# Conditional residual stack on one core: the last layer's tokens as a stacked high and low stationary operand, two passes instead of three

## Chip, cores and metric

One Trainium2 chip, one of its cores. The metric is device time in microseconds of one launch, the median of several runs: 1297.83 us for the kernel before (three runs, 1297.15 to 1298.43).

## What is computed

The reference takes x (64 batches of 64 tokens with 256 features) and a conditioning vector of 8 numbers for each batch, and adds four layers to x one after the other. The change touches the last one alone:

```python
def _L3_cond_ref(x, y, weight, mask, bias):
    masked_w = weight * mask[None, :, :]
    w_bot = jnp.einsum('bg,got->bot', y, masked_w)
    return jnp.einsum('bnt,bot->bno', x, w_bot) + bias
x = x + _L0_cond_ref(...)      # base product and eight low-rank experts
x = x + _L1_cond_ref(...)      # top-2 of 8 experts and a shared one
x = x + _L2_cond_ref(...)      # top-1 of 8 experts
x = x + _L3_cond_ref(x, cond_8, L3_cond_weight, L3_cond_mask, L3_cond_bias)
```

In the last layer each of the 64 batches has a 256 x 256 matrix of its own, a sum over 8 masked matrices weighted by the batch's conditioning vector. The kernel builds these matrices (with the identity added, for the residual) and multiplies the batch's tokens by them.

## The kernel before, in words

Every product is done on TensorE in a narrow fp32 format with the operands split in two: a high part, rounded by a ScalarE copy, and a low part, the rest, made by a subtraction. `split3` (L599 to L603) issues three matmuls for a product: low weights with high x (L601), high weights with low x (L602), high with high (L603). In the last layer the tokens are the stationary operand (64 columns, one batch, 128 features) and the batch's matrix is the moving one (256 columns).

`layer3` (L1109) runs on all engines at once, each with its own in-order program. Work is cut in 4 groups of 16 batches (g), each of 8 pairs of batches (p = 0 to 7), 32 pairs in all; a tile is 4 batches, two pairs. For each group the matrices of the next one are built at the same time, in 16 blocks of columns (m = 0 to 15): four of them at the group's start (p = 0), two with each of the pairs p = 1 to 6, none at p = 7 (`pair_of`, L1135). For group 0 the first blocks are built before the layer, and the last group builds nothing.

- TensorE (L1169 to L1200): a pair is 2 batches x 2 feature halves x 3 matmuls of 256 columns into one of four banks of PSUM, interleaved with the build matmuls of `build_columns` (L620, L624; 8 or 12 small ones for each quarter of a pair). Ahead of a pair it waits for the tile's low part (L1182, tiles made two ahead of use in two buffers), for the output of the pair four before (L1183, `s_o`), and ahead of each batch for the low part of the block four before (L1188, `s_blo`), whose bank the new block overwrites.
- ScalarE (L1203 to L1223): for each pair the high parts of the blocks just built (`hi`, L1211), and in even pairs the high part of the next tile (`tile_hi`, L1206).
- GpSimd (L1228 to L1231): nothing but the low part of each tile (`tile_lo`, L1151) once ScalarE has made the high part.
- VectorE (L1240 to L1254): for each pair first the low parts of its blocks (`lo`, L1237), then the output: bank plus bias into a staging buffer (L1251, 64 partitions).
- SyncE (L1257 to L1271): stores each pair as it is staged.

The order of the work is the order in which each engine's program is written; semaphores count what other engines have done. Staging has two buffers for the first three groups (`gel`), and one for each pair in the last group (`parts`).

Of the kernel before, what the change touches and what calls it, by code (L numbers as in the profile page):

```python
# [1 line left out]

# [5 lines left out]
ALU = mybir.AluOpType  # L19
ACT = mybir.ActivationFunctionType  # L20
AX_X = mybir.AxisListType.X
F32 = mybir.dt.float32
# [4 lines left out]
ds = bass.ds  # L27

P = 128
NB, TOK, D = 64, 64, 256  # L30
NE = 8
KD = D // P
BLK = 4
BT = BLK * TOK
CH = 2 * BT
# [34 lines left out]
def wait(eng, sem, value):  # L70

    if not isinstance(value, int) or value > 0:
        eng.wait_ge(sem, value)
# [525 lines left out]
def split3(mm, out, w_hi, w_lo, x_hi, x_lo, start, stop, **kw):  # L599

    mm(out, w_lo, x_hi, start=start, stop=False, **kw)  # L601
    mm(out, w_hi, x_lo, start=False, stop=False, **kw)  # L602
    return mm(out, w_hi, x_hi, start=False, stop=stop, **kw)  # L603
# [24 lines left out]
def wbot(mem, g):  # L628

    if g % 2:  # L630
        return mem["wodd"][:, :, :, :]
    return mem["xhl"][:, :, :, :].rearrange("p b k t -> p (b k t)").rearrange(
        "p (b h o) -> p b h o", b=GB, h=2)
# [6 lines left out]
def mixed(mem, g, m, h):  # L640

    return wbot(mem, g)[:, :, h, ds(m * PB * SL, PB * SL)]
# [466 lines left out]
def layer3(nc, sem, mem, banks, s_b, bias3, out_tok):  # L1109

    xg, acc, gel, bias3_b = (mem[k] for k in ("xg", "acc", "gel", "bias3_b"))  # L1120
    ps_b, ps_o = banks[0:4], banks[4:8]

    s_xhi = sem("s_xhi_3")
    s_xlo0 = sem("s_xlo0_3")
    s_xlo = sem("s_xlo_3")
    s_bhi = sem("s_bhi")
    s_blo = sem("s_blo")
    s_p = sem("s_p")
    s_bias3 = sem("s_bias3")
    s_o = sem("s_o")  # L1130
    s_out = [sem(f"s_out_{u}") for u in range(2)]
    s_out_last = sem("s_out_last")
    before_last = (NG - 1) * GB // 2

    def pair_of(g, p):  # L1135

        if g + 1 == NG:
            ms = ()
        elif p == 0:
            ms = range(4)  # L1140
        else:
            ms = range(2 * p + 2, min(2 * p + 4, NBK))
        return 8 * g + p, 4 * g + p // 2, ms

    def tokens(ap):
        return ap.rearrange("p k (b t) -> p k b t", b=BLK)

    def tile_lo(eng, tile, u, done):

        eng.wait_ge(s_xhi, tile + 1)  # L1150
        eng.tensor_tensor(tokens(xg[:, u, KD:, :]), acc[:, ds(tile * BLK, BLK), :, :]  # L1151
                          .rearrange("p b k t -> p k b t"),
                          tokens(xg[:, u, 0:KD, :].bitcast(F32)), ALU.subtract).then_inc(done, 1)

    def staged(pair):

        if isinstance(pair, int) and pair >= before_last:
            at = (pair - before_last) * 2 * CH
            ap = mem["parts"][0:TOK, at:at + 2 * CH].bitcast(F32)
        else:  # L1160
            ap = gel[0:TOK, pair % 2, :]
        return ap.rearrange("p (b o) -> p b o", b=2)

    with nc.Block() as block:
        @block.tensor
        def _(pe):
            mm = nc.tensor.matmul

            for g in range(NG):  # L1169
                for p in range(GB // 2):  # L1170
                    pair, tile, ms = pair_of(g, p)
                    q, u = p % 4, tile % 2
                    if p == 0:
                        if g > 0:
                            for m in ms:
                                pe.wait_ge(s_blo, g * NBK + m - 3)
                                build_columns(mm, mem, g + 1, m, ps_b[m], range(PB)).then_inc(s_b, 1)
                        ms = ()
                        wait(pe, s_blo, NBK * g)
                    if p % 2 == 0:  # L1180

                        pe.wait_ge(s_xlo if tile else s_xlo0, max(tile, 1))  # L1182
                    wait(pe, s_o, pair - 3)  # L1183
                    for b in range(2):
                        at = ((q % 2) * 2 + b) * TOK
                        w = [wbot(mem, g)[:, 2 * p + b, h, :] for h in range(2)]
                        if ms:
                            pe.wait_ge(s_blo, g * NBK + ms[b] - 3)  # L1188
                        for k in range(KD):
                            m = split3(mm, ps_o[q][0:TOK, b * D:(b + 1) * D],  # L1190
                                       xg[:, u, k, at:at + TOK], xg[:, u, KD + k, at:at + TOK],
                                       w[0][:, k * D:(k + 1) * D], w[1][:, k * D:(k + 1) * D],
                                       start=k == 0, stop=k == KD - 1)
                            if b == 1 and k == KD - 1:
                                m.then_inc(s_p, 1)
                            if ms:
                                c = build_columns(mm, mem, g + 1, ms[b], ps_b[ms[b] % 4],
                                                  range(k * PB // KD, (k + 1) * PB // KD))
                        if ms:
                            c.then_inc(s_b, 1)  # L1200

        @block.scalar
        def _(se):  # L1203
            def tile_hi(tile, u):
                wait(se, s_p, 2 * tile - 2)
                se.activation(tokens(xg[:, u, 0:KD, :]), acc[:, ds(tile * BLK, BLK), :, :]  # L1206
                              .rearrange("p b k t -> p k b t"), ACT.Copy).then_inc(s_xhi, 1)

            def hi(g, m, e):
                se.wait_ge(s_b, (g - 1) * NBK + m + 1)  # L1210
                se.activation(mixed(mem, g, m, 0), built(ps_b[e]), ACT.Copy).then_inc(s_bhi, 1)  # L1211

            tile_hi(0, 0)

            for g in range(NG):
                for p in range(GB // 2):
                    _, tile, ms = pair_of(g, p)
                    if p == 0:
                        wait(se, s_p, 8 * g)
                    for m in ms:  # L1220
                        hi(g + 1, m, m % 4)
                    if p % 2 == 0 and tile + 1 < NB // BLK:
                        tile_hi(tile + 1, (tile + 1) % 2)  # L1223

        @block.gpsimd
        def _(pool):

            tile_lo(pool, 1, 1, s_xlo)  # L1228
            with pool.Fori(1, NB // BLK // 2) as i:
                for u in range(2):  # L1230
                    tile_lo(pool, 2 * i + u, u, s_xlo)  # L1231

        @block.vector
        def _(dve):
            def lo(g, m, e):
                dve.wait_ge(s_bhi, (g - 1) * NBK + m + 1)
                nc.vector.tensor_tensor(mixed(mem, g, m, 1), built(ps_b[e]), mixed(mem, g, m, 0).bitcast(F32),  # L1237
                                        ALU.subtract).then_inc(s_blo, 1)

            tile_lo(nc.vector, 0, 0, s_xlo0)  # L1240
            for g in range(NG):
                for p in range(GB // 2):
                    pair, _, ms = pair_of(g, p)
                    for m in ms:
                        lo(g + 1, m, m % 4)
                    if pair == 0:
                        dve.wait_ge(s_bias3, 16)
                    dve.wait_ge(s_p, pair + 1)
                    if g < NG - 1:
                        wait(dve, s_out[p % 2], 16 * (pair // 2))  # L1250
                    nc.vector.tensor_tensor(  # L1251
                        staged(pair),
                        ps_o[p % 4][0:TOK, :].rearrange("p (b o) -> p b o", b=2),
                        bias3_b[0:TOK, :].unsqueeze(1).broadcast_to([TOK, 2, D]), ALU.add).then_inc(s_o, 1)  # L1254

        @block.sync
        def _(sp):  # L1257
            sp.dma_start(bias3_b[:, :], bias3).then_inc(s_bias3, 16)

            def store(pair, src, done):  # L1260
                sp.wait_ge(s_o, pair + 1)
                sp.dma_start(out_tok[ds(pair * 2, 2), :, :].rearrange("b t o -> t b o"), src).then_inc(done, 16)

            with sp.Fori(0, before_last // 2) as i:
                for u in range(2):
                    store(2 * i + u, staged(u), s_out[u])
            for pair in range(before_last, NB // 2):
                store(pair, staged(pair), s_out_last)
            for u in range(2):
                sp.wait_ge(s_out[u], 16 * (before_last // 2))  # L1270
            sp.wait_ge(s_out_last, 16 * (NB // 2 - before_last))  # L1271
# [70 lines left out]
```

## Time and profile before

| | |
|---|---|
| median of three runs | 1297.83 us |
| lowest, highest run | 1297.15, 1298.43 us |
| span of the profiled execution, first to last instruction | 1296.7 us (its own launch time is not listed apart) |
| TensorE matmul busy | 1264.9 us, 98% |
| VectorE, ScalarE, GpSimd busy | 1009.0, 794.6, 448.0 us |
| mean granted TensorE clock | 0.994 of full |
| last layer: first token matmul | 1214.34 us |
| last layer: end of the last VectorE output | 1293.82 us |

The span leaves out what lies around the instructions, here about 1.1 us against the median. Busy times are sums over an engine's instructions; the length of a matmul is modelled, and successive ones overlap, so that the distance between their starts (the pitch) is what a stream of them costs. A clock of 1.00 is full speed.

### The profile page before, as it was taken

The page shows a single profiled execution, that of the slowest core. Times are in us where ns is not written, and L with a number is a line of the kernel's source. Part 1 is how long each engine was busy: PE and PEld are TensorE (multiplying, and loading weights), DVE is VectorE, ACT ScalarE, POOL GpSimd, SP SyncE. Part 2 cuts the span into 40 slices and gives each one's busy share as a digit, 9 for nine tenths or more (in the row PEclk, how much of TensorE's full clock was granted, in tenths as well). Part 3 has the DMA queues.
Part 4 walks back from the last instruction along what each step waited for, and adds up shares of the span by engine and source line. Part 5 has one row for each costly group of instructions (what it writes and reads, how often), then busy time and mean ns, then how long its engine had stood idle before and what let it go on. Part 6 is the DMA issues. An engine that isn't in the chain of part 4 may idle for free. (4 is left out here: it accounts for less than half of the span.)

```text
span 1296.7 us, 34122 instructions
## 1 busy us (share of the span) xinstructions
PE 1264.9 (98%) x11428; PEld 1250.9 (96%) x11428; DVE 1009.0 (78%) x1437; ACT 794.6 (61%) x1241; POOL 448.0 (35%) x622
## 2 busy tenths in 40 slices
PE   7999999999999999999999999999998999999898
PEld 6999999999999999999999999999998999999787
DVE  7778888777777777787777777777776898888575
ACT  3566666666665666666666666666565877777353
POOL 5434224200033223332233223332332466666222
PEclk9999999999999999999999999999999999999899
DMA  5121111100455555555555555555554355553022
GB/s 158 44 99 34 42 56 32 44 4 0 171 181 184 187 179 192 176 188 178 186 183 180 191 175 192 178 186 181 183 186 148 124 179 178 168 187 122 22 51 66
DMA packets 44428, 175.60 MB, mean 135 GB/s; under 512 B 7008, under 2 KB 15456, under 8 KB 44384
## 3 DMA queue, kind: packets, MB, share of 16 engines
q1 hardware_dynamic: 44384, 175.02, 40.3%
q8 instruction: 27, 0.44, 0.1%
q14 instruction: 17, 0.14, 0.0%
HBM read 166.60 MB, written 4.19 MB: 132 GB/s over the span
## 5 line engine op out<-in xcount | busy, mean ns | idle before, releaser
L601 PE MATMUL bank<-xg,whl 128*128 128x256 f32 x1568 | 443.4, 283 | 2.6 <-POOL xg L784 1.9
L602 PE MATMUL bank<-xg,whl 128*128 128x256 f32 x1568 | 441.3, 281 | 0.0
L603 PE MATMUL bank<-xg,whl 128*128 128x256 f32 x1568 | 441.0, 281 | 0.0
L942 ACT ACTIVATE whl<-raw 128x1024 fp32r<-128x1024 f32 x257 | 272.4, 1060 | 192.6 <-PE bank L603 191.4
L1017 DVE TENSOR_TENSOR whl<-raw,whl 128x1024 fp32r<-128x1024 f32 x257 | 322.3, 1254 | 86.8 <-ACT whl L942 86.1
L601 PE MATMUL bank<-ahl,whl 128*128 128x256 f32 x1072 | 303.4, 283 | 5.4 <-DVE ahl L1085 2.9
L603 PE MATMUL bank<-ahl,whl 128*128 128x256 f32 x1072 | 303.1, 283 | 0.0
L602 PE MATMUL bank<-ahl,whl 128*128 128x256 f32 x1072 | 302.5, 282 | 0.0
L601 PEld LDWEIGHTS bank<-xg,whl 128*128 128x128 f32 x1568 | 296.1, 189 | 5.0 <-issue 4.8
L602 PEld LDWEIGHTS bank<-xg,whl 128*128 128x128 f32 x1568 | 295.7, 189 | 0.0
L603 PEld LDWEIGHTS bank<-xg,whl 128*128 128x128 f32 x1568 | 295.1, 188 | 0.0
L809 POOL TENSOR_TENSOR acc<-acc,y 128x128 f32 x240 | 162.7, 678 | 287.5 <-DVE y L1043 224.1
L1073 DVE TENSOR_TENSOR bank<-bank,gel 128x512 f32<-128x512 f32 x216 | 151.0, 699 | 122.9 <-PE bank L603 115.9
L978 ACT ACTIVATE gel<-bank 128x512 f32<-128x512 f32 x216 | 129.3, 599 | 163.2 <-PE bank L603 163.2
L601 PEld LDWEIGHTS bank<-ahl,whl 128*128 128x128 f32 x1072 | 203.5, 190 | 7.1 <-DVE ahl L1085 4.0
L603 PEld LDWEIGHTS bank<-ahl,whl 128*128 128x128 f32 x1072 | 203.9, 190 | 0.0
L602 PEld LDWEIGHTS bank<-ahl,whl 128*128 128x128 f32 x1072 | 203.5, 190 | 0.0
L795 POOL CAST xg<-xhl 128x256 fp32r x152 | 96.6, 649 | 305.0 <-PE bank L603 284.8
L1023 DVE TENSOR_TENSOR whl<-raw,whl 128x512 fp32r<-128x512 f32 x258 | 196.6, 762 | 0.0
L1085 DVE TENSOR_TENSOR ahl<-bank,ahl 128x512 fp32r<-128x512 f32 x260 | 177.4, 682 | 2.7 <-ACT ahl L993 2.7
L601 PE MATMUL bank<-xhl,whl 128*128 (+1 forms) x608 | 173.8, 286 | 5.3 <-PEq L242 2.6
L602 PE MATMUL bank<-xhl,whl 128*128 (+1 forms) x608 | 172.8, 284 | 0.0
(129 smaller groups left out, 1694.2 us busy)
## 6 DMA issues: line engine op xcount, KB each, us to landing
raw<-in_w SPq DMA_DIRECT2D x200, 768.0 KB, 4.3
acc<-in_x SPq DMA_DIRECT2D x8, 512.0 KB, 3.6
parts<-stage SPq DMA_DIRECT2D x96, 32.0 KB, 1.8
out<-gel SPq DMA_DIRECT2D x24, 128.0 KB, 2.4
stage<-in_weight SPq DMA_DIRECT2D x8, 256.0 KB, 2.9
stage<-in_mask SPq DMA_DIRECT2D x8, 256.0 KB, 3.1
parts<-last SPq DMA_DIRECT2D x32, 32.0 KB, 1.8
out<-parts SPq DMA_DIRECT2D x8, 128.0 KB, 2.4
```

Source lines behind the costliest of these rows:

```text
L601: mm(out, w_lo, x_hi, start=start, stop=False, **kw)
L602: mm(out, w_hi, x_lo, start=False, stop=False, **kw)
L603: return mm(out, w_hi, x_hi, start=False, stop=stop, **kw)
L795: pool.tensor_copy(xg[:, u, :, j * TOK:(j + 1) * TOK], xhl[:, ds(batch, 1), :, :].rearrange("p b k t -> p (b k) t"))\
L809: pool.tensor_tensor(a, a, y[:, j * KD * TOK:(j + 1) * KD * TOK], ALU.add).then_inc(s_add, 1)
L942: se.activation(whl[:, p, 0, 0:GU], raw[:, s % RAWS, 0:GU], ACT.Copy).then_inc(s_whi, 1)
L978: se.activation(gel[:, p, :], ps_gate[p][:, :], ACT.Gelu_apprx_tanh).then_inc(s_gel, 1)
L1017: nc.vector.tensor_tensor(whl[:, p, 1, 0:GU], raw[:, s % RAWS, 0:GU], whl[:, p, 0, 0:GU].bitcast(F32), ALU.subtract).then_inc(s_wlo, 1)
L1023: nc.vector.tensor_tensor(whl[:, p, 1, GU:], raw[:, s % RAWS, GU:], whl[:, p, 0, GU:].bitcast(F32), ALU.subtract).then_inc(s_dlo, 1)
L1073: nc.vector.tensor_tensor(act1[:, :], ps_up[p][:, :], gel[:, p, :], ALU.mult).then_inc(s_act, 1)
L1085: nc.vector.tensor_tensor(ahl[:, p, 1, :], act1[:, :], ahl[:, p, 0, :].bitcast(F32), ALU.subtract).then_inc(s_alo, 1)
```

## The change

Each tile keeps, for each batch and feature half, the 64 tokens' high part and low part side by side, so that the two make one stationary operand of 128 columns. It is multiplied with the low weights and with the high weights. PSUM rows 0 to 63 then hold what the high tokens give, rows 64 to 127 what the low tokens give (the product of low with low, left out before, is now in it). The output is the sum of both halves and the bias: ScalarE copies the upper rows to SBUF (`upper_out`), GpSimd adds the bias to them (`with_bias`), VectorE adds the lower rows of the bank. In the last group VectorE adds the bias itself for the odd pairs. The high and the low part of a tile are made in two instructions each.

```diff
@@ -1130,6 +1119,11 @@
     s_o = sem("s_o")
     s_out = [sem(f"s_out_{u}") for u in range(2)]
     s_out_last = sem("s_out_last")
+    s_up3 = sem("s_up3")
+    s_low3 = sem("s_low3")
+    s_self = sem("s_self")
+    xs = xg[:, :, :, :].rearrange("p u c t -> p u (c t)").rearrange(
+        "p u (k b h t) -> p u k b h t", k=KD, b=BLK, h=2)
     before_last = (NG - 1) * GB // 2
 
     def pair_of(g, p):
@@ -1148,18 +1142,28 @@
     def tile_lo(eng, tile, u, done):
 
         eng.wait_ge(s_xhi, tile + 1)
-        eng.tensor_tensor(tokens(xg[:, u, KD:, :]), acc[:, ds(tile * BLK, BLK), :, :]
-                          .rearrange("p b k t -> p k b t"),
-                          tokens(xg[:, u, 0:KD, :].bitcast(F32)), ALU.subtract).then_inc(done, 1)
-
-    def staged(pair):
+        for k in range(KD):
+            m = eng.tensor_tensor(xs[:, u, k, :, 1, :], acc[:, ds(tile * BLK, BLK), k, :],
+                                  xs[:, u, k, :, 0, :].bitcast(F32), ALU.subtract)
+        m.then_inc(done, 1)
+
+    def half(pair, rows):
 
         if isinstance(pair, int) and pair >= before_last:
             at = (pair - before_last) * 2 * CH
-            ap = mem["parts"][0:TOK, at:at + 2 * CH].bitcast(F32)
+            ap = mem["parts"][rows, at:at + 2 * CH].bitcast(F32)
         else:
-            ap = gel[0:TOK, pair % 2, :]
+            ap = gel[rows, pair % 2, :]
         return ap.rearrange("p (b o) -> p b o", b=2)
+
+    def staged(pair):
+        return half(pair, slice(0, TOK))
+
+    def upper(pair):
+        return half(pair, slice(TOK, P))
+
+    def bias_rows():
+        return bias3_b[TOK:, :].unsqueeze(1).broadcast_to([TOK, 2, D])
 
     with nc.Block() as block:
         @block.tensor
@@ -1182,15 +1186,15 @@
                         pe.wait_ge(s_xlo if tile else s_xlo0, max(tile, 1))
                     wait(pe, s_o, pair - 3)
                     for b in range(2):
-                        at = ((q % 2) * 2 + b) * TOK
+                        at = (q % 2) * 2 + b
                         w = [wbot(mem, g)[:, 2 * p + b, h, :] for h in range(2)]
                         if ms:
                             pe.wait_ge(s_blo, g * NBK + ms[b] - 3)
                         for k in range(KD):
-                            m = split3(mm, ps_o[q][0:TOK, b * D:(b + 1) * D],
-                                       xg[:, u, k, at:at + TOK], xg[:, u, KD + k, at:at + TOK],
-                                       w[0][:, k * D:(k + 1) * D], w[1][:, k * D:(k + 1) * D],
-                                       start=k == 0, stop=k == KD - 1)
+                            x = xs[:, u, k, at, :, :].rearrange("p h t -> p (h t)")
+                            for h in (1, 0):
+                                m = mm(ps_o[q][:, b * D:(b + 1) * D], x, w[h][:, k * D:(k + 1) * D],
+                                       start=k == 0 and h == 1, stop=k == KD - 1 and h == 0)
                             if b == 1 and k == KD - 1:
                                 m.then_inc(s_p, 1)
                             if ms:
@@ -1203,8 +1207,17 @@
         def _(se):
             def tile_hi(tile, u):
                 wait(se, s_p, 2 * tile - 2)
-                se.activation(tokens(xg[:, u, 0:KD, :]), acc[:, ds(tile * BLK, BLK), :, :]
-                              .rearrange("p b k t -> p k b t"), ACT.Copy).then_inc(s_xhi, 1)
+                for k in range(KD):
+                    m = se.activation(xs[:, u, k, :, 0, :], acc[:, ds(tile * BLK, BLK), k, :], ACT.Copy)
+                m.then_inc(s_xhi, 1)
+
+            def upper_out(pair):
+
+                se.wait_ge(s_p, pair + 1)
+                if pair < before_last:
+                    wait(se, s_o, pair - 1)
+                se.activation(upper(pair), ps_o[pair % 4][TOK:, :].rearrange("p (b o) -> p b o", b=2),
+                              ACT.Copy).then_inc(s_up3, 1)
 
             def hi(g, m, e):
                 se.wait_ge(s_b, (g - 1) * NBK + m + 1)
@@ -1214,21 +1227,40 @@
 
             for g in range(NG):
                 for p in range(GB // 2):
-                    _, tile, ms = pair_of(g, p)
+                    pair, tile, ms = pair_of(g, p)
                     if p == 0:
                         wait(se, s_p, 8 * g)
                     for m in ms:
                         hi(g + 1, m, m % 4)
                     if p % 2 == 0 and tile + 1 < NB // BLK:
                         tile_hi(tile + 1, (tile + 1) % 2)
+                    upper_out(pair)
 
         @block.gpsimd
         def _(pool):
 
+            def with_bias(pair, u, tiles):
+
+                pool.wait_ge(s_xlo, tiles)
+                pool.wait_ge(s_up3, pair + 1)
+                at = pair if isinstance(pair, int) else u
+                pool.tensor_tensor(upper(at), upper(at), bias_rows(), ALU.add).then_inc(s_low3, 1)
+
             tile_lo(pool, 1, 1, s_xlo)
-            with pool.Fori(1, NB // BLK // 2) as i:
+            pool.wait_ge(s_bias3, 16)
+            with pool.Fori(0, before_last // 4) as i:
                 for u in range(2):
-                    tile_lo(pool, 2 * i + u, u, s_xlo)
+                    pair, tile = 4 * i + 2 * u, 2 * i + u + 2
+                    with_bias(pair, 0, tile - 1)
+                    pool.wait_ge(s_low3, pair + 1)
+                    tile_lo(pool, tile, u, s_xlo)
+                    with_bias(pair + 1, 1, tile)
+            for pair in range(before_last, NB // 2, 2):
+                tile = min(pair // 2 + 2, NB // BLK - 1)
+                if pair // 2 + 2 == tile:
+                    pool.wait_ge(s_low3, before_last + (pair - before_last) // 2)
+                    tile_lo(pool, tile, tile % 2, s_xlo)
+                with_bias(pair, 0, tile)
 
         @block.vector
         def _(dve):
@@ -1243,15 +1275,19 @@
                     pair, _, ms = pair_of(g, p)
                     for m in ms:
                         lo(g + 1, m, m % 4)
-                    if pair == 0:
-                        dve.wait_ge(s_bias3, 16)
-                    dve.wait_ge(s_p, pair + 1)
+                    by_self = pair >= before_last and pair % 2 == 1
+                    if by_self:
+                        dve.wait_ge(s_up3, pair + 1)
+                        nc.vector.tensor_tensor(upper(pair), upper(pair), bias_rows(), ALU.add).then_inc(s_self, 1)
+                        dve.wait_ge(s_self, (pair - before_last) // 2 + 1)
+                    else:
+                        dve.wait_ge(s_low3, pair + 1 if pair < before_last else (pair + before_last) // 2 + 1)
                     if g < NG - 1:
                         wait(dve, s_out[p % 2], 16 * (pair // 2))
                     nc.vector.tensor_tensor(
                         staged(pair),
                         ps_o[p % 4][0:TOK, :].rearrange("p (b o) -> p b o", b=2),
-                        bias3_b[0:TOK, :].unsqueeze(1).broadcast_to([TOK, 2, D]), ALU.add).then_inc(s_o, 1)
+                        upper(pair), ALU.add).then_inc(s_o, 1)
 
         @block.sync
         def _(sp):
```

## Rows read from the trace of the kernel before

**Rows 1.** The page, part 1, busy time, share of span, instructions by engine.

```profile
PE 1264.9 (98%) x11428; PEld 1250.9 (96%) x11428; DVE 1009.0 (78%) x1437; ACT 794.6 (61%) x1241; POOL 448.0 (35%) x622
```

**Rows 2.** Timeline of PE at the layer's start: start, us, engine, line, instruction.

```profile
1214.34 0.48 PE L601 MATMUL bank<-xhl,xg 128*64 128x256 f32 x1 [3.52 <-DVE xg L1151]
...
1217.61 0.65 PE L620 MATMUL bank<-ysel,parts 128*128 128x64 bf16 x8
...
1218.54 0.41 PE L603 MATMUL bank<-xhl,xg 128*64 128x256 f32 x1
1218.76 0.65 PE L620 MATMUL bank<-ysel,parts 128*128 128x64 bf16 x8
```

**Rows 3.** The same timeline some microseconds later, one quarter of a pair.

```profile
1226.77 0.41 PE L620 MATMUL bank<-ysel,parts 128*128 128x64 bf16 x8
...
1227.40 0.41 PE L620 MATMUL bank<-ysel,parts 128*128 128x64 bf16 x8
```

**Rows 4.** Timeline, VectorE, two outputs in the last group.

```profile
1283.34 0.68 DVE L1251 TENSOR_TENSOR parts<-bank,bias_b 64x512 f32<-64x512 f32 x1 [1.77 <-PE bank L603]
...
1284.74 0.68 DVE L1251 TENSOR_TENSOR parts<-bank,bias_b 64x512 f32<-64x512 f32 x1 [0.72 <-PE bank L603]
```

**Rows 5.** Timeline of PE in the third layer, stationary operand of 128 columns.

```profile
1195.79 0.28 PE L601 MATMUL bank<-ahl,whl 128*128 128x256 f32 x1
...
1198.88 0.28 PE L603 MATMUL bank<-xg,whl 128*128 128x256 f32 x1
```

**Rows 6.** Timeline of all engines, the hand-over of a tile in group 1.

```profile
1246.24 0.62 ACT L1206 ACTIVATE xg<-acc 128x512 fp32r<-128x512 f32 x1
...
1246.57 0.41 PE L620 MATMUL bank<-ysel,parts 128*128 128x64 bf16 x8
...
1247.01 0.60 ACT L1211 ACTIVATE xhl<-bank 128x512 fp32r<-128x512 f32 x1 [0.15 <-PE bank L620]
1247.04 1.29 POOL L1151 TENSOR_TENSOR xg<-acc,xg 128x512 fp32r<-128x512 f32 x1 [5.17 <-ACT xg L1206]
...
1248.38 0.13 PEld L601 LDWEIGHTS bank<-wodd,xg 128*64 128x64 f32 x1 [0.26 <-POOL xg L1151]
...
1252.43 1.29 POOL L1151 TENSOR_TENSOR xg<-acc,xg 128x512 fp32r<-128x512 f32 x1 [4.11 <-ACT xg L1206]
```

**Rows 7.** Groups by line and shape, last layer: busy us, mean ns, idle before.

```profile
L1237 DVE TENSOR_TENSOR wodd<-bank,wodd 128x512 fp32r<-128x512 f32 x32 | 21.8, 691 | 13.3 <-ACT wodd L1211 13.3
L1151 POOL TENSOR_TENSOR xg<-acc,xg 128x512 fp32r<-128x512 f32 x15 | 19.2, 1281 | 57.9 <-ACT xg L1206 57.9
```

**Rows 8.** Groups by line and shape, whole span, shapes of other lengths.

```profile
L504 ACT ACTIVATE ahl<-y 128x256 fp32r<-128x256 f32 x16 | 6.7, 418 | 23.3 <-DVE y L422 22.7 <-PE bank L603 0.5
...
L776 POOL COPY stage<-acc 128x128 f32 x88 | 39.2, 455 | 35.9 <-POOL xg L784 17.9 <-issue 16.7 <-POOLq L715 1.0
L784 POOL TENSOR_TENSOR xg<-stage,xg 128x512 fp32r<-128x512 f32 x22 | 34.8, 1581 | 9.9 <-ACT xg L953 9.5
```

**Rows 9.** Timeline by windows, last layer: PE, PEld, DVE, ACT, POOL busy, then clock.

```profile
1213.50:1214.00 0.50, 0.00 (x0) 0.00 (x0) 0.40 (x1) 0.50 (x3) 0.00 (x0) 0.58 0.07 23
...
1220.00:1220.50 0.50, 0.50 (x10) 0.50 (x10) 0.43 (x1) 0.04 (x1) 0.00 (x0) 0.59 0.31 70
...
1280.00:1281.70 1.70, 0.42 (x4) 0.18 (x3) 1.56 (x3) 0.80 (x2) 1.35 (x2) 1.00 0.03 7
```

**Rows 10.** Windows and a PE timeline row where the second layer starts.

```profile
66.00:67.00 1.00, 0.81 (x6) 0.84 (x7) 0.00 (x0) 0.83 (x1) 0.00 (x0) 0.85 0.92 301
67.00:68.00 1.00, 1.00 (x6) 1.00 (x6) 0.75 (x1) 0.98 (x2) 0.58 (x1) 0.50 0.99 406
...
70.00:71.00 1.00, 1.00 (x10) 1.00 (x10) 0.10 (x1) 0.17 (x1) 0.61 (x2) 0.94 0.99 356
...
66.19 0.36 PE L601 MATMUL bank<-xhl,whl 128*128 128x256 f32 x1 [2.63 <-PEq L242]
```

**Rows 11.** The chain of work that ended last, its last long piece.

```profile
1293.14 0.68 DVE parts L1251
```

## The prediction

> **What bounds the kernel now.** The page's busy times come first: TensorE is busy 98% of the span, every other engine less than 80% [rows 1]. So fewer matmuls are worth something where TensorE really runs without waits. The last layer is about 79.5 us of the span: its first token matmul starts at 1214.34 [rows 2], its last output ends at 1293.14 + 0.68 = 1293.82 [rows 11]. In that layer I read the timeline. A pair without build work costs 1.40 us for 12 matmuls, 0.117 each, seen as the distance of two outputs [rows 4]. A quarter of a pair with build work (three token matmuls, eight small ones) costs 0.63 us [rows 3], so a pair 2.52. At the layer's start the same quarter takes 1.15 us, and one token matmul 0.22 [rows 2]: the clock is at the lower of its two levels, 1.2 instead of 2.4 GHz.
>
> The view to look at last is the hand-over of a tile. Eight small build matmuls take 0.63 - 3 x 0.117 = 0.28 of issue, so those of 1246.57 are through near 1246.85, and ScalarE's `hi` starts at 1247.01: 0.2 us [rows 6]. In an even pair ScalarE does its last `hi` (0.60) and then `tile_hi` (0.62), GpSimd `tile_lo` (1.29) after 0.18, and TensorE starts 0.05 behind that. From the pair's last build matmul it is 0.20 + 0.60 + 0.62 + 0.18 + 1.29 + 0.05 = 2.94 to the start of the pair after next, against 2.52 of the pair in between. TensorE waited 0.26 for the tile shown, and two tiles, so two pairs, stand 1252.43 - 1247.04 = 5.39 us apart [rows 6], a group of eight pairs about 21.6. GpSimd waited 57.9 us in the layer [rows 7]: it has time, but its hand-over to TensorE has none.
>
> **What it removes.** 4 of 12 matmuls a pair, 128 in all. The remaining eight have 128 stationary columns. In the third layer such matmuls start (1198.88 - 1195.79) / 26 = 0.119 us apart [rows 5]; the wider operand costs 0.002 each. A pair without builds falls from 1.40 to 0.95, one with builds from 2.52 to 2.52 - 4 x 0.117 + 8 x 0.002 = 2.07. Gross: 32 x 0.45 = 14.4 us, and some 0.8 more at the slow start.
>
> **What it adds.** ScalarE: 32 copies of 64x512, for which the trace has the 128x512 copy from PSUM, 0.60 [rows 6]; `tile_hi` in two of 256, 2 x 0.418 [rows 8] = 0.84 for 0.62. GpSimd: `tile_lo` in two of 256; between 0.455 for 128 elements [rows 8] and 1.281 for 512 [rows 7] that is 0.73 each, 1.46 for 1.29. And 28 bias adds of 64x512: never seen on 64 partitions. Lower end half of 1.28, upper end the loaded 1.58 [rows 8]; I take 1.28, the same length on the same engine. VectorE: outputs as now, 0.68, and four own adds of about 0.69 in the last group. Sums for a group of eight pairs: ScalarE 16 x 0.60 + 4 x 0.84 + 8 x 0.60 = 17.8, VectorE 16 x 0.69 + 8 x 0.68 = 16.5, TensorE some 17.7. No engine is overloaded against the present 21.6. The loads don't decide; the order does.
>
> **The order.** GpSimd's program runs bias(n), tile_lo(n/2 + 2), bias(n + 1) for each even n. The tile in the middle waits for `tile_hi`, which ScalarE issues only in pair n + 2, after that pair's `hi`s, and so after TensorE has finished the builds of pair n + 2. So bias(n + 1), which could be done a pair and a half earlier, is queued behind it. VectorE waits in program order for bias(n + 1) before the output of n + 1, and behind that wait stand the `lo`s of pair n + 2, for which TensorE waits ahead of the builds of pair n + 4. Two chains that ran beside each other become one. Step by step, from the end E of an even pair on TensorE:
>
> hi 0.20 + 0.60 = 0.80; tile_hi 1.64; tile_lo from 1.82 to 3.28; bias of the odd pair before, 0.05 + 1.28, at 4.61; its output 0.05 + 0.68, at 5.34; first `lo` of the even pair 0.69 [rows 7], at 6.03; TensorE starts the next even pair at 6.07 and ends it at 8.14 (the second `lo`, at 6.72, comes before its second half).
>
> The odd pair in between runs in the first 2.07 us, and TensorE then idles 4.0. Two pairs take 8.14 us instead of 5.39: +2.75, where the matmuls alone would give -0.9. The point of balance: a chain of 5.39 - 2.07 = 3.32 from E to the next start; this one is 6.07.
>
> At a group's border it is longer. After pair 6 ends: pair 7 to 0.95, two blocks of 24 small matmuls (0.035 each, rows 3's quarter less its token matmuls) to 2.63, a wait for the `lo` of pair 6, block three and four from 6.07 to 7.75, fourth `hi` 8.55, tile_hi 9.39, tile_lo 11.03, bias(7) 12.36, output 13.09, four `lo`s at 13.78, 14.47, 15.16, 15.85; pair 1 from 13.83 to 15.90, pair 2 to 17.97.
>
> **The sum.** The first tile is some 0.4 us later by the split instructions, so pair 0 starts at 1214.7; pair 0 at lower clock 8 x 0.22 = 1.7, pair 1 four quarters of 1.15 - 0.22 = 0.93, 3.7, pair 2 about 2.1 (the clock returned near 1220.3 [rows 9]): pair 2 ends at 1222.3. Then two steps, a border, two steps, a border, two steps: 6 x 8.14 + 2 x 17.97 = 84.8, to 1307.1 at pair 22. The last group has no builds, but GpSimd takes tile_lo(14) and (15) ahead of bias(24) and (26), and from pair 28 on TensorE waits for the outputs of four pairs before: from pair 22's end, output 23 at 10.5, output 24 at 13.9, 25 at 15.3, 26 at 16.7, 27 at 18.1, pair 31 ends at 19.1, and the outputs 28 to 31, each second one with its own add, end at 22.3. That is 1329.4 against 1293.82, +35.6; the store behind it is as now. The profiled span of 1296.7 stands 1.1 us under the median of 1297.83; I carry the difference over: 1333.4 at full clock.
>
> **The clock.** TensorE's idle stretch of 4.0 us in each step decides the rest. A gap of 2.63 us at 66.19 was followed by the lower clock (0.85, then 0.50) up to about 70.1 [rows 10]. The gap of 3.52 us [rows 2] saw it fall at about 1213.6 and return at about 1220.3 [rows 9]. One of 1.3 us kept 1.00 [rows 9]. With the lower clock a pair with builds is 3.7, not 2.07: 1.65 a step, about 3.2 a border, 6.5 a group, 19.5 in all. Since twelve gaps of about 4 us are all longer than the two that saw it fall, but the return within a pair is likely now and then, I take two thirds, 13 us: 1346.
>
> The Trainium skill (TensorE: Matmul & The Clock Gate, "HAM oscillation — how this bites in real kernels") says that a loop in which every burst of matmuls is followed by a longer wait starts each burst with the clock down again. By it the sum would be 1353; with the clock of the 1.3 us gap it would be 1333. The trace agrees in its two long gaps.
>
> **The rivals.**
> - *The wait is there, the clock holds* in most steps: 1333. For it: the lower clock needs a gap that falls right, and bias adds at half price shorten the gaps. Against: both long gaps of the trace.
> - *Faster, 1284.* The bias of the odd pair is out before VectorE asks for it, and TensorE's work sets the pace: -14.4 - 0.8 + 0.4 at the start + 1.4 at the end (upper copy and own add after the last pair, 0.05 + 0.60 + 0.05 + 0.69) = -13.4. It decides itself at GpSimd's middle instruction: it needs a chain under 3.32. Even with the bias add at 0.64 and the tile unsplit it is 5.0 and more. It would take a wrong reading of ScalarE's order.
> - *No change, 1298.* The chain is shorter than I read, and ScalarE's 17.8 of work with its hand-overs (0.2 from TensorE for each) fills the present 21.6 a group.
> - *The narrow saving isn't there*: with 128 columns to load the pitch doesn't fall with the count. Rows 5 speak against it, 0.119; it would only add to a slower result.
>
> **How the numbers follow.** Chances: wait and lower clock 0.54 (own range 1336 to 1364), wait at full clock 0.36 (1318 to 1340), faster 0.07, no change 0.03. Lower end: bias at 0.64 in twelve chain passes -7.7, unsplit prices (-0.22 and -0.17) -4.7, from 1333: 1321. Upper end: all at lower clock, 1353, and both GpSimd terms 0.3 dearer in twelve passes, +7: 1360. Some 3 to 4 us either way for the start and last group, priced from single rows: 1318 to 1364. A measurement of this kernel tells 0.2% (2.6 us) from no change. Faster 0.07, same 0.03, slower 0.90.
>
> **What would show it.** If right: GpSimd's bias adds alternate one right after the output before, one right after a tile; VectorE's outputs of odd pairs wait for GpSimd; TensorE has gaps of 3.5 to 4 us every two pairs, ended by VectorE's `lo`; the layer takes some 115 to 130 us; clock rows of 0.50 in it. The eight matmuls at 0.119 and bias adds of 1.3 us confirm the terms. Wrong: two pairs in under 5.4 us, or VectorE waiting for TensorE as now.

## The result, and the profile after

The changed kernel takes 1353.8 us (median of 4 runs, 1350.4 to 1354.9) against 1297.6 before. The ratio is 1.0429, interval 1.0414 to 1.0444: slower by 56.2 us. The profiled execution took 1354.03 us with a span of 1352.3. Outside the last layer nothing moved: the first token matmul starts at 1214.04 (before: 1214.34, [rows 2]), the last output ends at 1348.71 + 0.68 = 1349.39 (before: 1293.82, [rows 11]). The layer grew from 79.5 to 135.4 us, by 55.9 (the prediction's sign was 115 to 130).

The page, part 1, of the changed kernel, to be read beside [rows 1]. TensorE's share falls by three points with 128 matmuls fewer, and GpSimd has 39 us more:

```profile
PE 1278.3 (95%) x11300; PEld 1265.5 (94%) x11300; DVE 1012.1 (75%) x1442; ACT 813.9 (60%) x1289; POOL 487.2 (36%) x665
```

The waits in the layer (1212 to 1353): who waited for whom, us in total, times, longest.

```profile
POOL xg L1146 <- ACT xg L1211: 73.3, 14, 9.3
DVE gel L1287 <- POOL gel L1247: 67.9, 13, 7.0
...
PE bank L1196 <- DVE wodd L1269: 20.7, 6, 4.7
...
ACT gel L1219 <- DVE gel L1287: 19.0, 9, 3.2
...
PE bank L1196 <- DVE xhl L1269: 10.5, 3, 4.5
```

This is a ring. VectorE's outputs wait 67.9 us for GpSimd's bias adds; GpSimd waits 73.3 us for ScalarE's high parts of tiles; ScalarE's high parts stand behind TensorE's builds; and TensorE waits for VectorE's low parts of the blocks (L1269), which stand behind those outputs. Before, GpSimd waited as well, 57.9 us [rows 7], but nobody stood behind it except TensorE's next tile. ScalarE's own wait for VectorE, 19.0 us, is that of its copy of the upper rows for a free staging buffer; in the step below it lies beside the ring.

One step of it, pair 4 to pair 6 of the first group, in the timeline. First ScalarE, GpSimd and VectorE:

```profile
1232.47 0.60 ACT L1224 ACTIVATE wodd<-bank 128x512 fp32r<-128x512 f32 x1 [1.48 <-PE bank L609]
1232.97 0.71 ACT L1211 ACTIVATE xg<-acc 128x256 fp32r<-128x256 f32 x2
...
1233.88 1.42 POOL L1146 TENSOR_TENSOR xg<-acc,xg 128x256 fp32r<-128x256 f32 x2 [6.14 <-ACT xg L1211]
1235.46 2.49 POOL L1247 TENSOR_TENSOR gel<-gel,bias_b 64x512 f32<-64x512 f32 x2 [0.16 <-POOL xg L1146]
...
1236.76 0.68 DVE L1287 TENSOR_TENSOR gel<-bank,gel 64x512 f32<-64x512 f32 x1 [6.18 <-POOL gel L1247]
1237.47 1.29 DVE L1269 TENSOR_TENSOR wodd<-bank,wodd 128x512 fp32r<-128x512 f32 x2
```

Then TensorE: the first matmuls of pair 5, the last of its build matmuls, and pair 6.

```profile
1232.25 0.78 PE L1196 MATMUL bank<-xhl,xg 128*128 128x256 f32 x2
...
1235.43 0.19 PE L613 MATMUL bank<-band 128*128 128x64 bf16 x1
1238.31 0.47 PE L1196 MATMUL bank<-xhl,xg 128*128 128x256 f32 x2 [2.69 <-DVE wodd L1269]
```

Read it from 1232.25, where pair 4 ends and pair 5 begins: last `hi` 1232.47, tile's high part to 1233.68, its low part to 1235.30, then at once two bias adds, that of the odd pair first, and 0.05 us after it the output that had waited 6.18 us; behind that the `lo`s, and TensorE goes on at 1238.31. That is 6.06 us after 1232.25. In between TensorE ran pair 5, the first quarter of it at the lower clock, and stood still for 2.69. Pair 6 takes 2.73 us, up to the first matmul of pair 7:

```profile
1241.04 1.19 PE L1196 MATMUL bank<-xhl,xg 128*128 128x256 f32 x8
```

The clock, in windows of the same timeline (behind the five engines' busy times and counts stands the granted clock, here 0.50, 1.00 and 0.50):

```profile
1230.00:1233.00 3.00, 3.00 (x32) 2.71 (x30) 0.58 (x1) 1.12 (x3) 0.00 (x0) 0.50 0.20 46
...
1238.00:1241.00 3.00, 2.69 (x55) 2.54 (x56) 2.73 (x5) 0.73 (x2) 0.00 (x0) 1.00 0.22 53
...
1247.00:1248.00 1.00, 1.00 (x20) 1.00 (x21) 0.97 (x2) 1.00 (x2) 0.00 (x0) 0.50 0.31 74
```

The mean granted clock over the whole span is 0.972, before 0.994.

### The profile page after: what moved, and what is told of

Its sections match the earlier page's. It is cut to its first block and busy times, and to the rows that moved or that the text cites. A ratio compares the mean times of both kernels' runs of the same rounds, so it can differ in the third digit from the quotient of the medians.

```text
span 1352.3 us, 34025 instructions
## 1 busy us (share of the span) xinstructions
PE 1278.3 (95%) x11300; PEld 1265.5 (94%) x11300; DVE 1012.1 (75%) x1442; ACT 813.9 (60%) x1289; POOL 487.2 (36%) x665
```

## Experiments

Ratios are against runs of the kernel before that were taken beside each experiment (medians 1297.0 to 1297.9).

### The order of GpSimd's adds

```diff
                     with_bias(pair, 0, tile - 1)
-                    pool.wait_ge(s_low3, pair + 1)
+                    with_bias(pair + 1, 1, tile - 1)
+                    pool.wait_ge(s_low3, pair + 2)
                     tile_lo(pool, tile, u, s_xlo)
-                    with_bias(pair + 1, 1, tile)
```

> GpSimd's program takes both pairs' bias adds ahead of the tile: bias(n), bias(n + 1), tile_lo(n / 2 + 2). Same instructions, same counts as in the changed kernel. Theory (order): bias(n + 1) no longer waits for the tile, so the gaps of 3 to 5 us on TensorE go; what is left of the chain from an even pair's end to the pair after next is 0.20 + 0.60 + 0.82 + 0.18 + 1.41 + 0.05 = 3.26 us, so two pairs cost 3.26 + 2.07 = 5.3 us, about what they cost before; with the longer last group (5 us) I expect 1298 to 1306, clock 0.98 or more. Rival (load: the added 19 us of ScalarE, 37 us of GpSimd, and transfers through SBUF cost the time wherever they stand): over 1335.

Measured: 1309.0 us, ratio 1.0090 (1.0073 to 1.0107). Moving one add in front of one tile takes off 44.8 of the 56.2 us, with the same instructions on every engine; the clock's part, below, goes with the gaps and is in these 44.8. The rival, load, is out. The time is 3 us above my range, and VectorE still waits for GpSimd. The waits of this kernel in its layer:

```profile
DVE gel L1287 <- POOL gel L1247: 25.1, 16, 3.0
POOL xg L1146 <- ACT xg L1211: 19.2, 11, 3.7
```

25.1 us in place of 67.9. And GpSimd's timeline there shows the other side of the edit, a tile now behind the adds (at 1239.62, 0.28 after the second):

```profile
1236.82 2.52 POOL L1247 TENSOR_TENSOR gel<-gel,bias_b 64x512 f32<-64x512 f32 x2 [0.16 <-POOL xg L1146]
1239.62 1.41 POOL L1146 TENSOR_TENSOR xg<-acc,xg 128x256 fp32r<-128x256 f32 x2 [0.28 <-POOL gel L1247]
```

### The gaps filled

```diff
+            def filler(q, n):
+                for _ in range(n):
+                    mm(ps_o[q][:, 0:D], mem["band"][:, 0:P], mem["band"][:, 0:D], start=True, stop=True)
...
+                                if m == 2:
+                                    wait(pe, s_o, pair - 3)
+                                    filler(q, 24)
...
                     wait(pe, s_o, pair - 3)
+                    if g + 1 < NG and (p in (4, 6) or (p == 1 and g > 0)):
+                        filler(q, 38 if p == 1 else 28)
```

> The changed kernel with idle TensorE filled: 28 throwaway matmuls of 256 columns (0.107 us each by the clock, 3.0 us) ahead of pairs 4 and 6 of each group that builds, 24 ahead of the third block at a group's start, 38 ahead of pair 1. They write a PSUM range that the pair overwrites. Theory (a lower clock costs about 20 us of the 56 on top of the waits): the clock stays 1.00 in the layer after its first microseconds, two pairs take 8.0 instead of 8.5 to 10.2 us, and the time falls to 1333 to 1340. Rival (the clock costs nothing, since TensorE waits anyway; the difference to 1333 is longer instructions): within 3 us of 1353.8. If the throwaway matmuls run past the waits they add instead, and the time is over 1354.

Measured: 1339.3 us, ratio 1.0327 (1.0310 to 1.0344), 14.5 us less than the changed kernel for 292 matmuls more. The ring is still there (VectorE's outputs wait 57.0 us for GpSimd's adds); what has gone is the lower clock, though not everywhere: the last group has no filler. Windows of this kernel, clock 1.00 twice, then 0.50 in the last group:

```profile
1230.00:1250.00 20.00, 19.09 (x305) 17.38 (x304) 6.60 (x10) 9.86 (x20) 10.19 (x11) 1.00 0.15 35
1250.00:1270.00 20.00, 18.56 (x277) 16.55 (x275) 9.89 (x16) 9.49 (x19) 8.99 (x10) 1.00 0.12 29
...
1315.00:1317.00 2.00, 1.97 (x9) 1.97 (x10) 0.68 (x1) 0.09 (x1) 1.55 (x3) 0.50 0.28 66
```

GpSimd makes a tile at the same point of each even pair, so its tiles give the distance from the end of pair 2 to the end of pair 22. In the filled kernel:

```profile
1222.97 1.42 POOL L1146 TENSOR_TENSOR xg<-acc,xg 128x256 fp32r<-128x256 f32 x2 [4.87 <-ACT xg L1220]
...
1310.11 1.41 POOL L1146 TENSOR_TENSOR xg<-acc,xg 128x256 fp32r<-128x256 f32 x2 [4.73 <-ACT xg L1220]
```

87.1 us at full clock, where the prediction's sum has 84.8. The same two tiles in the changed kernel:

```profile
1223.68 1.41 POOL L1146 TENSOR_TENSOR xg<-acc,xg 128x256 fp32r<-128x256 f32 x2 [4.99 <-ACT xg L1211]
...
1325.62 1.41 POOL L1146 TENSOR_TENSOR xg<-acc,xg 128x256 fp32r<-128x256 f32 x2 [6.99 <-ACT xg L1211]
```

101.9 us, so the lower clock costs 14.8 there; the whole kernels differ by 14.5. What it costs in the last group is not in this difference.

### A dose on the link

The changed kernel, the odd pairs' bias added twice in the first three groups:

```diff
                 at = pair if isinstance(pair, int) else u
+                if u == 1:
+                    pool.tensor_tensor(upper(at), upper(at), bias_rows(), ALU.add).then_inc(s_twice, 1)
+                    pool.wait_ge(s_twice, tiles - 1)
                 pool.tensor_tensor(upper(at), upper(at), bias_rows(), ALU.add).then_inc(s_low3, 1)
```

> The changed kernel with the bias of the 12 odd pairs of the first three groups added twice by GpSimd, one add after the other (those pairs' output has the bias twice). A dose on the one link that is in question. Theory (the add of the odd pair lies on the chain that sets each two-pair step): every step grows by 1.26 + 0.1 us, 12 of them, 16 us, perhaps 2 more or less by the clock: 1366 to 1374. Rival (GpSimd's adds are beside the path): within 3 us of 1353.8.

Measured: 1371.2 us, ratio 1.0564 (1.0548 to 1.0580). That is 17.4 more for twelve adds of 1.26 and their hand-overs of 0.1 to 0.16: 1.45 each. What is put on this link comes out in full.

### The tile in one instruction each

```diff
-                for k in range(KD):
-                    m = se.activation(xs[:, u, k, :, 0, :], acc[:, ds(tile * BLK, BLK), k, :], ACT.Copy)
-                m.then_inc(s_xhi, 1)
+                se.activation(xs[:, u, :, :, 0, :], acc[:, ds(tile * BLK, BLK), :, :]
+                              .rearrange("p b k t -> p k b t"), ACT.Copy).then_inc(s_xhi, 1)
```

and the same in `tile_lo`.

> The changed kernel with a tile's high part and low part made in one instruction each, as before the change, in the new layout. Theory (both lie on the chain): ScalarE 0.62 for 0.82 and GpSimd 1.28 for 1.41, 0.33 us less in each of 12 steps, 4 us less, and 0.4 at the start: 1348 to 1351. If the strided single instruction costs as much as the two: within 1.5 us of 1353.8.

Measured: 1348.1 us, ratio 1.0385 (1.0364 to 1.0406): 5.7 less, at the edge of what was expected (4.4) and with a wide spread of runs (1344.8 to 1350.7). The two links in front of the bias add are on the chain too. The split was not free, and it was not needed.

### No bias, and two matmuls alone

In the first of these the output lacks the bias and GpSimd makes tiles only:

```diff
-                    with_bias(pair, 0, tile - 1)
...
                     tile_lo(pool, tile, u, s_xlo)
-                    with_bias(pair + 1, 1, tile)
...
-                        dve.wait_ge(s_low3, ...)
+                    dve.wait_ge(s_up3, pair + 1)
```

> The bias is left out of the output (this is the part of the computation that is missing): GpSimd makes tiles only, VectorE waits for ScalarE's copy alone. Theory (order): all of the loss goes, as GpSimd's adds are out of the chain; the hand-over of a tile at 3.26 us still holds two pairs to 5.3, so most of the matmuls saved aren't seen: 1290 to 1297. Rival (two passes are worth their 15 us as soon as the wait is gone): 1283 to 1286. Rival (ScalarE's copy of the upper half is the cost): over 1320.

Measured: 1293.3 us, ratio 0.9970 (0.9957 to 0.9982). The second is the kernel before with one matmul of three left out, that of high weights and low tokens:

```diff
-                            m = split3(mm, ps_o[q][0:TOK, b * D:(b + 1) * D],
-                                       xg[:, u, k, at:at + TOK], xg[:, u, KD + k, at:at + TOK],
-                                       ...
+                            for h in (1, 0):
+                                m = mm(ps_o[q][0:TOK, b * D:(b + 1) * D], xg[:, u, k, at:at + TOK],
+                                       w[h][:, k * D:(k + 1) * D],
+                                       start=k == 0 and h == 1, stop=k == KD - 1 and h == 0)
```

> The kernel before with the matmul of high weights and low tokens left out (that product is missing from the output), 64-column stationary operand, nothing else changed: what a pass less is worth with no added work. Gross 15 us. If TensorE alone set the pace: 1282 to 1284. By the hand-over of a tile (2.94 us, now no longer covered by a pair of 2.05) about 0.5 to 0.9 us come back in each of eleven two-pair steps: 1286 to 1292.

Measured: 1286.2 us, ratio 0.9915 (0.9899 to 0.9932). A pass less is worth 10.8 us here, not the gross 15. TensorE's waits for tiles explain a part: they are 2.7 us, before 0.3. Both times are inside their ranges. What the stacked layout adds besides the bias (ScalarE's copies, the split tile, the wider operand) takes another 7.1 away. One piece of it can be read in the traces, the wider operand. A quarter of a pair at full clock with two token matmuls and eight small ones, first with 64 stationary columns (the second kernel), then with 128 (the first):

```profile
1222.40 0.43 PE L1191 MATMUL bank<-xhl,xg 128*64 128x256 f32 x2
...
1222.91 0.43 PE L1191 MATMUL bank<-xhl,xg 128*64 128x256 f32 x2
```

```profile
1222.23 0.48 PE L1196 MATMUL bank<-xhl,xg 128*128 128x256 f32 x2
...
1222.80 0.48 PE L1196 MATMUL bank<-xhl,xg 128*128 128x256 f32 x2
```

0.51 against 0.57 (0.513 and 0.570 over three quarters each): about 0.2 us for each of the 18 pairs with builds, an estimate of 4 us in all (4 x 0.057 x 18). A pair with builds saves 0.25, not 0.45. The copies and the split tile were not told apart. With split tiles as in the change, then, 3.7 us is all that it could have gained with the bias for nothing; whole tiles without a bias were not run.

### The bias behind the output

The whole computation, in another order: VectorE adds both halves as soon as ScalarE has copied the upper one, and GpSimd adds the bias to the staged rows, where only the store waits for it. Both pairs' adds stand ahead of the tile, as in the first experiment.

```diff
-                pool.wait_ge(s_up3, pair + 1)
+                pool.wait_ge(s_o, pair + 1)
-                pool.tensor_tensor(upper(at), upper(at), bias_rows(), ALU.add).then_inc(s_low3, 1)
+                pool.tensor_tensor(staged(at), staged(at), bias_rows(), ALU.add).then_inc(s_low3, 1)
...
-                        dve.wait_ge(s_low3, ...)
+                    dve.wait_ge(s_up3, pair + 1)
...
-                sp.wait_ge(s_o, pair + 1)
+                    sp.wait_ge(s_low3, pair + 1)
```

> The whole computation. VectorE adds the lower rows of the bank and ScalarE's copy of the upper rows as soon as the copy is there; the bias is added behind it, on the staged rows, by GpSimd (VectorE for the odd pairs of the last group), both pairs ahead of the tile, and the store waits for that. Theory: GpSimd's adds leave the chain of VectorE and TensorE, as in the kernel without a bias (1293.3), but they can still hold a tile back as in the kernel with the adds first: 1292 to 1300, clock 0.99. Rival (the store two pairs before, now 1.3 us later, blocks VectorE's staging buffer): 1305 to 1315.

> The kernel with the bias behind the output, and a tile's high and low part in one instruction each. Theory: the hand-over of a tile is 0.33 us shorter and holds TensorE in most two-pair steps, so 2 to 4 us under the kernel with the bias behind: 1289 to 1297. Rival (GpSimd's order, not the tile's length, holds TensorE): the same time within 1 us.

Measured: 1301.6 us, ratio 1.0032 (1.0020 to 1.0044), and with whole tiles 1298.1, ratio 1.0005 (0.9994 to 1.0016). The first is 1.6 above its range, the second 1.1, though whole tiles are worth the 3.5 us expected. The waits of the second in its layer:

```profile
POOL gel L1245 <- DVE gel L1279: 9.5, 13, 2.0
POOL xg L1145 <- ACT xg L1209: 8.4, 8, 3.5
...
DVE gel L1279 <- DMA out<-gel: 6.2, 8, 1.9
...
PE bank L1195 <- POOL xg L1145: 6.0, 5, 2.0
```

Of GpSimd's 57.9 us of waits 18 are left, tiles come late by 6.0 us in five places, and VectorE waits 6.2 us for stores that now start an add later. So the first rival, the staging buffer, holds as a wait but not at its price (1305 to 1315). The second, that the tile's length is not what counts, fails by its own measure: it had no more than 1 us, and whole tiles gave 3.5. A last edit put the tile ahead of the bias in the last group:

```diff
-                with_bias(pair, 0, tile - 1 if pair // 2 + 2 == tile else tile)
                 if pair // 2 + 2 == tile:
-                    pool.wait_ge(s_low3, before_last + (pair - before_last) // 2 + 1)
+                    pool.wait_ge(s_low3, before_last + (pair - before_last) // 2)
                     tile_lo(pool, tile, tile % 2, s_xlo)
+                with_bias(pair, 0, tile)
```

> The kernel with the bias behind the output and whole tiles, with one more edit: in the last group GpSimd makes a tile's low part ahead of the even pair's bias instead of behind it. Nobody but the store waits for that bias now. Theory (in the last group TensorE waits 2.0 and 0.9 us for tiles that stand behind a bias add in GpSimd's queue): 1 to 3 us less than the 1298.1 of that kernel, 1295 to 1297. Rival (the last outputs and stores, one add later, give it back): within 0.7 us of 1298.

Measured: 1297.5 us, ratio 1.0000 (0.9990 to 1.0009). The expected 1 to 3 us didn't come. The time is in the rival's range, but neither account of it is shown: TensorE's waits for tiles in the last group, 2.03 us ahead of this edit and 2.02 behind it (the other 0.94 and 1.02), did not shorten at all. So they did not come from the bias add in GpSimd's queue; what sets them stays open.

```profile
1280.13 5.63 PE L1195 MATMUL bank<-wodd,xg 128*128 128x256 f32 x32 [2.03 <-POOL xg L1145]
```

```profile
1284.17 5.58 PE L1195 MATMUL bank<-wodd,xg 128*128 128x256 f32 x32 [2.02 <-POOL xg L1145]
```

With all four products and the bias, no version here beats the kernel before.

## Why the prediction was right, and where it was off

The order on GpSimd, the central step, is shown: the swap gives back 44.8 us, the dose costs 17.4. The chain was priced at 6.07 us from an even pair's end to the next even pair's start, and one step in the trace has 6.06. So close a match is partly luck, as the terms erred in opposite ways: ScalarE's copies overlap (the two half copies take 0.71 instead of 0.84, and start 0.50 after the last `hi` instead of 0.60), and the hand-overs from GpSimd to itself and from VectorE to TensorE are 0.16 and near 0.2 instead of 0.05 and 0.04. The bias add on 64 partitions takes 1.264 us, 1.28 taken. One sign did not come: the bias adds do not alternate, both run behind the tile. The waits of TensorE were forecast at 3.5 to 4 us and go from 2.1 to 4.5 between pair 2 and pair 22; those ahead of pair 6 of a group are the short ones.

The forecast of 1346 is 7.8 us low. Before the clock's share the prediction's sum is 1333.4; the measured time is 20.4 above that, where 13 were taken for the clock. From the traces:

- Clock between pair 2 and pair 22: 14.8 us, 1.8 more than taken.
- Pairs with builds: 2.3 us. All were priced at 2.07. With the operand of 128 columns those with eight small matmuls a quarter take 2.27, and pair 6 of a group, which has twelve, takes 2.73. It ends one two-pair step in each of three groups, so that is 2.0 of the 2.3. The width was priced at 0.002 us a matmul, from a stream without small ones; next to them it is 0.057 a quarter.
- The last group: 25.4 us from the end of pair 22 (1323.99) to the last output, where 22.3 were reckoned, at full clock. After the wait of 4.70 us ahead of 1330.54 its pairs start at the lower clock (0.50 in the window from 1332 to 1334), and output 24 ends 15.3 us after pair 22 instead of 13.9, which is 1.4. VectorE's own adds were sized 0.69 and take 0.984 each (the line below), 1.2 us in sum. One tile's low part takes 1.95 where 1.46 was taken, 0.5 more.
- The launch around the layer: 4.6 us in the profiled execution, 4.0 carried over.

```profile
L1281 DVE TENSOR_TENSOR parts<-parts,bias_b 64x512 f32<-64x512 f32 x4 | 3.9, 984 | 0.1
```

With the start, 0.2 earlier, this makes the whole difference to within 0.3 us. That the last group's 1.4 is the clock's is argued from these rows; no run has the last group filled. The same holds for the filled kernel's 1339.3, which is for this reason not the full-clock time of the changed kernel throughout.

With every burst of matmuls at the lower clock the sum was 1353, next to the measured 1353.8, but not for that reason: the trace has steps at full clock (1238 to 1241 above), and the clock's part is 14.8 and perhaps 1.4 more, not 19.5. The Trainium skill (TensorE: Matmul & The Clock Gate, "HAM oscillation — how this bites in real kernels") has each burst behind a longer wait start with the clock down; here most bursts did and the one at 1238.31 did not.

Of the rivals, "faster, 1284" fell on the order, as written. It was also too high a hope by itself: it put TensorE's matmuls as the pace once the wait is gone, and the kernel without a bias shows 1293.3. "No change" has the number of the reordered kernels, 1297.5 to 1309, but whether ScalarE's load sets their pace, as it says, was not tested.

The sentence that GpSimd "has time" was true before the change; 28 adds of 1.26 then take 35 us of its 57.9.

## What to carry to other kernels

When work is moved to an idle engine, write down its program and ask of each wait what stands behind it. The engine's idle share doesn't tell: here one add queued behind a wait for the future turned 128 matmuls fewer into 56 us lost, and the swap of two lines brought back 45. Price the hand-over chain between two uses of TensorE before the matmuls: when it is as long as the work that covers it, fewer matmuls uncover it. And a gap of some microseconds can be charged twice, once as a wait and again in the lower clock of what follows: here the clock's part was about 15 of 56 us.

## What the hardware showed that I had not expected

Gaps of nearly the same length went differently. In the changed kernel the clock was 1.00 after the gap of 2.69 us before 1238.31 (window above), while in the kernel before the one of 2.63 us was followed by 0.50 [rows 10]. Of two others in the changed kernel, it was the shorter one that was followed by longer matmuls:

```profile
1278.63 0.48 PE L1196 MATMUL bank<-wodd,xg 128*128 128x256 f32 x2 [2.39 <-DVE xhl L1269]
```

```profile
1318.99 0.76 PE L1196 MATMUL bank<-xhl,xg 128*128 128x256 f32 x2 [2.12 <-DVE wodd L1269]
```

After 2.39 us the clock is 1.00 (window 1278.6 to 1280), after 2.12 it is 0.50 (1319 to 1320). Here a gap's length alone doesn't say whether the clock falls: between 2.1 and 2.7 us both were seen.

VectorE and GpSimd slow each other where VectorE reads both operands from SBUF. In the last group of the kernel with the bias behind and whole tiles, these four stand together:

```profile
1284.83 0.69 DVE L1285 TENSOR_TENSOR parts<-parts,bias_b 64x512 f32<-64x512 f32 x1
...
1287.14 1.41 DVE L1285 TENSOR_TENSOR parts<-parts,bias_b 64x512 f32<-64x512 f32 x1
```

```profile
1284.88 1.77 POOL L1145 TENSOR_TENSOR xg<-acc,xg 128x512 fp32r<-128x512 f32 x1 [0.37 <-ACT xg L1209]
...
1286.73 1.28 POOL L1245 TENSOR_TENSOR parts<-parts,bias_b 64x512 f32<-64x512 f32 x1
```

Whichever starts second is the longer one: GpSimd 1.77 for 1.28 at 1284.88, VectorE 1.41 for 0.69 at 1287.14. Each ends 0.15 us earlier than if it had begun its whole undisturbed length when the other ended (1286.65 against 1285.52 + 1.28, 1288.55 against 1288.01 + 0.69). The Trainium skill (SBUF — State Buffer, "Summary: rules for kernel authors") says that when a VectorE instruction has two SBUF inputs and the GpSimd one reads SBUF, the second one to issue is blocked until the first has finished; these rows agree, but for the 0.15. The changed kernel's last group has the same pattern: VectorE's own adds of 1.38 and 1.18 us (at 1342.74 and 1345.46) begin beside GpSimd's adds at 1342.28 and 1344.81, the one of 0.69 at 1347.99 stands alone, and GpSimd's tile of 1.95 us (at 1338.68) has the one of 0.69 at 1339.35 in its middle.
